# Constant-mask matmuls ahead of TensorE's first transposes, and every engine's order planned anew

### What is the reference?

```python
h = relu(layernorm(x)); x = x + L0(h, adj)   # 2 layers (0, 1): u = h h^T / sqrt(D); a = softmax(u) * adj, rows rescaled
                                              #   ctx = (a*upper) (h Wl^T) + diag(a) (h Ws^T) + (a*lower) (h Wr^T); relu(norm(ctx))
h = relu(layernorm(x)); x = x + L1(h, adj)   # layer 2: 12 heads, softmax over the neighbours
h = relu(layernorm(x)); x = x + L2(h, adj)   # 2 layers (3, 4): u from h Wleft^T and h Wright^T, one each side of the diagonal
h = relu(layernorm(x)); x = x + L3(h, adj)   # layer 5: 12 heads, adj as a bias on the scores, then Wo
```

### Which lines change?

A new kind of step, `wm`, waits for the masks and runs six fp16 matmuls, each 128 by 128 weights against 256 columns of the constant `m_ul`, into one PSUM bank that nobody reads. Nine of them stand at the head of TensorE's list (54 matmuls), a tenth ahead of `u/0.0.0`, one behind `sc0.2.0`, and one between `pv1.2.0` and `pv0.2.0`. All five lists are ordered anew, PSUM banks too; on the sync engine the first weights move ahead of three of the adj loads, and some small steps move between GpSimd and VectorE.

```diff
     "sync": (
-        "ldx.0.1 ldx/0.0.0 lda.0.1 ldx/1.0.0 ldt.0.3 ldw.0.0 lda.0.2 ldx.0.2 ldw.1.0 ldt.0.1 ldb.0.0 lda.0.0 ldw.2.0 "
+        "ldx.0.1 ldt.0.2 ldx/0.0.0 ldx/1.0.0 ldw.0.0 ldw.1.0 lda.0.2 lda.0.0 lda.0.1 ldx.0.2 ldb.0.0 ldw.2.0 ldr.0.0 "
...
     "tensor": (
-        "T/0.0.0@01 T/1.0.0@01 T.0.1@23 u/0.0.0@4 hl/0.0.0@56 u.0.1@2 u/1.0.0@4 hl/1.0.0@56 hl.0.1@01 hr.0.0@34 T.0.2@01 "
+        "wm.1.2@0 wm.2.1@0 wm.0.3@0 wm.2.0@0 wm.2.3@0 wm.2.2@0 wm.1.1@0 wm.0.2@0 wm.1.3@0 T/0.0.0@01 T.0.1@23 wm.1.0@4 "
+        "u/0.0.0@4 T/1.0.0@01 hl/0.0.0@56 u/1.0.0@4 u.0.1@0 hl/1.0.0@56 hl.0.1@12 hr.0.0@34 A.0.0@5 T.0.2@67 hs.0.0@12 "
...
-        "hr.1.3@01 hs.1.3@23 sc0.2.0@4567 T.2.1@01 sc1.2.0@4567 k.2.1@01 cx.1.3@45 q.2.1@23 v.2.0@01 T.2.2@45 v.2.1@23 "
-        "sc1.2.1@0145 q.2.2@67 sc0.2.1@0145 pv1.2.0@6 pv0.2.0@7 k.2.2@01 T.2.3@23 v.2.2@67 q.2.3@12 sc0.2.2@0345 T.3.0@67 "
+        "sc0.2.0@2347 wm.0.0@5 T.2.1@56 sc1.2.0@2347 k.2.1@56 cx.1.3@01 q.2.1@23 v.2.0@45 T.2.2@01 v.2.1@23 sc1.2.1@0145 "
+        "q.2.2@67 sc0.2.1@0145 pv1.2.0@6 wm.0.1@7 pv0.2.0@7 k.2.2@01 T.2.3@23 v.2.2@67 q.2.3@12 sc0.2.2@0345 T.3.0@67 "
...
     "scalar": (
-        "ln.0.1 ln/0.0.0 ln/1.0.0 Th/0.0.0 wh.0.0 Th/1.0.0 Th.0.1 wh.1.0 un.0.1 un.0.0 ue.0.0 ue.0.1 wh.2.0 rs.0.0 ln.0.2 "
+        "ln.0.1 ln/0.0.0 Th/0.0.0 wh.0.0 ln/1.0.0 Th.0.1 Th/1.0.0 wh.1.0 un.0.0 ue.0.0 un.0.1 ue.0.1 wh.2.0 ln.0.2 rs.0.0 "
...
         for b in banks:
-            last[b] = tuple((reader, s, p) for reader in readers_of(kind, s))
+            last[b] = () if kind == "wm" else tuple((reader, s, p) for reader in readers_of(kind, s))
...
-                if kind == "T":
+                if kind == "wm":
+
+                    pe.wait_ge(masks_ready, 4)
+                    for _ in range(6):
+                        nc.tensor.matmul(dst[:, 0:2 * P], m_ul[:, 0, :], m_ul[:, :, :].rearrange("p k i -> p (k i)"),
+                                         start=True, stop=True)
+                elif kind == "T":
```

More of the change, by code:

```diff
@@ L339, in build @@
         done = {kind: sem(f"{kind}_done") for kind in TOTAL if kind not in (
-            "ldx", "lda", "ldt", "ldw", "ldb", "ldr", "tr00", "tr01", "tr02", "tr10", "tr11", "tr12", "tt", "st0", "st1")}
+            "wm", "ldx", "lda", "ldt", "ldw", "ldb", "ldr", "tr00", "tr01", "tr02", "tr10", "tr11", "tr12", "tt", "st0", "st1")}
         x_loaded = [[sem(f"x_loaded{p}_{g}") for g in range(J)] for p in range(PAIRS)]
```

### What does the profiler show before the change?

The page is one execution under the profiler, slowest core; times in us unless marked ns, Lnnn a source line. Parts: engine busy times, 40 slices in busy tenths (PEclk is TensorE's granted clock), DMA queues, the critical chain, the costliest instruction groups (busy, mean ns, idle before and its releaser), DMA issues.

```text
span 359.7 us, 9314 instructions; the slowest of 8 cores (354.9 to 359.7 us)
## 1 busy us (share of the span) xinstructions
PE 325.7 (91%) x3584; PEld 242.6 (67%) x3584; DVE 309.8 (86%) x1008; ACT 243.5 (68%) x531; POOL 204.7 (57%) x206
## 2 busy tenths in 40 slices
PE   0999999999999798299999999999999898979696
PEld 0766677676577576178778888788878685857454
DVE  3799989998989999579897967755789999999995
ACT  3683876664465877489999653656546698999950
POOL 4029436376738995347666435314354667797770
PEclk9999999999999899679999999999999999999999
DMA  7994216101400036909687420010000009186994
GB/s 181 300 318 130 67 67 194 70 3 22 132 3 0 3 59 122 196 22 138 94 126 156 89 66 2 2 46 1 2 2 0 2 5 139 39 120 99 163 153 176
DMA packets 57645, 31.55 MB, mean 88 GB/s; under 512 B 51712, under 2 KB 54272, under 8 KB 57600
## 3 DMA queue, kind: packets, MB, share of 16 engines
q1 hardware_dynamic: 55152, 21.91, 32.1%
q10 hardware_dynamic: 2448, 9.05, 9.0%
HBM read 16.79 MB, written 1.57 MB: 51 GB/s over the span
## 4 chain that ended last, share of the span: by engine, by line
PE 64%; DVE 15%; ACT 7%; DMA 6%; POOL 4%; issue 3%; SPq 1%; DVEq 0%; ACTq 0%
PE psum L1148 19%; PE psum L1149 18%; PE psum L1150 18%; DMA eT<-e 4%; PE psum L1177 4%; ACT scores L1116 4%; PE psum L1223 4%; DVE scores L937 3%; POOL e L638 3%; DMA stage_w<-weights 2%; DVE w_lo L659 2%; ACT e L997 1%; DVE hT L772 1%; DVE abs_h L945 1%; DVE p_lo L723 1%
## 5 line engine op out<-in xcount | busy, mean ns | idle before, releaser
L1148 PE MATMUL psum<-w_hi,hT 128*128 128x384 f16 x264 | 86.3, 327 | 2.5 <-DVE max_h L937 1.4
L1149 PE MATMUL psum<-w_lo,hT 128*128 128x384 f16 x264 | 86.2, 327 | 0.0
L1150 PE MATMUL psum<-w_hi,hT 128*128 128x384 f16 x264 | 86.1, 326 | 0.0
L1148 PE MATMUL psum<-hT,w_hi 128*128 128x256 f16 x288 | 80.1, 278 | 1.9 <-DVE hT L772 1.5
L1149 PE MATMUL psum<-hT,w_hi 128*128 128x256 f16 x288 | 79.9, 278 | 0.0
L1150 PE MATMUL psum<-hT,w_lo 128*128 128x256 f16 x288 | 79.8, 277 | 0.0
L1116 ACT ACTIVATE scores<-scores,max_h 128x128 f32<-128x128 f32 x192 | 59.7, 389 | 1.1 <-DVE abs_h L945 1.0
L638 POOL TENSOR_TENSOR e<-scores,e 128x512 f16<-128x512 f32 x39 | 45.9, 1191 | 25.3 <-ACT e L997 19.1
L571 POOL TENSOR_TENSOR rstd<-sigma,power 128x2 f32<-128x2 f32 (+1 forms) x33 | 23.8, 724 | 32.2 <-DVE sigma L691 30.8
L1148 PEld LDWEIGHTS psum<-w_hi,hT 128*128 128x128 f16 x264 | 25.8, 98 | 19.1 <-DVE max_h L937 1.6
L1150 PEld LDWEIGHTS psum<-w_hi,hT 128*128 128x128 f16 x264 | 25.9, 98 | 17.2 <-issue 0.2
(11 more groups left out here) (128 smaller groups left out, 875.7 us busy)
## 6 DMA issues: line engine op xcount, KB each, us to landing
stage_w<-weights ACTq DMA_DIRECT2D x13, 576.0 KB, 4.3
stage_w<-weights SPq DMA_DIRECT2D x6, 576.0 KB, 8.7
out<-work SPq DMA_DIRECT2D x8, 192.0 KB, 2.0
x_cur<-x SPq DMA_DIRECT2D x3, 384.0 KB, 8.4
row<-rows SPq DMA_DIRECT2D x1, 960.0 KB, 12.2
eT<-e SPq DMA_TRANSPOSE x48, 3.9
row<-rows SPq DMA_DIRECT2D x1, 576.0 KB, 10.0
row<-rows ACTq DMA_DIRECT2D x1, 576.0 KB, 4.4
```

The lines of the kernel that those rows point to most:

```text
L1148: nc.tensor.matmul(dst, lhs[0], rhs[0], start=first, stop=False)
L1149: nc.tensor.matmul(dst, lhs[0], rhs[1], start=False, stop=False)
L1150: return nc.tensor.matmul(dst, lhs[1], rhs[0], start=False, stop=last)
```

### How long did it take before?

| what | before |
|---|---|
| median of 3 runs (lowest to highest) | 382.18 us (361.6 to 382.48) |
| the profiled execution's own time | 361.5 us |
| its span, slowest core (core 1) | 359.7 us |
| spans of the 8 cores | 354.9 to 359.7 us |
| mean granted TensorE clock of the cores | 0.981 to 0.990 |
| busy share PE / DVE / ACT / POOL | 91% / 86% / 68% / 57% |

### Did it help?

Slower: a run takes 0.9% more time than it did.

Over 20 executions of each, the changed kernel took 366.75 us in the median (362.85 to 411.0), and the kernel before 361.62 us (360.08 to 391.52). The ratio after to before is 1.009, 95% interval [1.006, 1.012]: about 3.3 us slower on 361.6. The profiled execution took 367.26 us.

The account below looks back on a forecast made before the run. TensorE was taken to bound the kernel over nearly the whole span. The profiled 361.5 us, plus 0.6 for the start, 1 for later fillers and zero for the orders, gave about 363 us, range 357 to 383.

Parts of the forecast that it names:

- The new orders: Whole kernel, all five lists: nothing in the profile rows prices them, so taken as zero, give or take 5 us.
- The leading matmuls: Start: 54 matmuls end at 11.3 us, 2.1 us behind the old first transpose; first projection near 15 us, 1.6 us later.
- Net +0.6 us for the start: Start: projection 1.6 us later, less about 1 us back from work off half clock or done before that projection.
- +1 us for the three later filler steps: Later fillers: each costs 0.66 us at full clock, 1.3 at half, where TensorE is not waiting; +1 us together.
- The wait behind the 10.42 us DMA transpose of layer 2: Layer 2: this wait and the half clock after it stay, as no filler stands inside the wait.
- the strongest way to faster: Layer 2: new order ends the 10.42 us transpose 5 us sooner, clock worth 3 more, giving 354 us; faster by over 2% 0.12.
- 363 us: Whole kernel: the sum 361.5 + 0.6 + 1, against the profiled execution; chance of staying within 2% 0.76.

### Why was the prediction close on the start and wrong about the new orders?

The main cause of the measured 0.9% is the new order of the five lists, with the small steps that move between engines, and not the filler matmuls. The new lists with all twelve filler steps taken out took 1.0078 of the time before [1.0044, 1.0113], 2.8 us, against 1.009 [1.006, 1.012] with them. The old lists with the nine leading filler steps put in front took 1.0024 [1.0000, 1.0047]. Taken as the mean over all cores, the first is 3.7 us longer than the kernel before and the second 1.8 us.

Point by point:

- *The new orders were taken as zero, give or take 5 us.* This is the step that failed. They cost 2.8 us on the slowest core and 3.7 us in the mean over the cores, in two places. The first is layers 0 and 1. There TensorE had no idle time from 15 to 90 us; on the slowest core it got 0.81 us of it before 45 us and 1.03 us up to 90 us, mostly at steps whose PSUM banks VectorE had still to read. With the old order kept up to the last part of layer 1 and the new one behind it, without fillers, the ratio was 1.0049 [1.0027, 1.0071], and TensorE reached the same work at 96.2 us instead of 98.7. The second is the last layer: with the new order there alone, the kernel took 1.0052 [1.0021, 1.0083], about 1.9 us. The traces show longer waits for the DMA transposes there (2.0 to 5.2 us on each core of the changed kernel, 0 to 2.2 before) and stretches of 3.4 or 6.8 us at half clock on 5 of its 8 cores, none before. Which of the two weighs more stays open.
- *The leading matmuls end at 11.3 us and the first projection starts near 15 us, 1.6 us late.* Right: on the slowest core the transposes started at 11.69 us and the projection at 15.20; the median over the cores was 14.6 against 13.3 us.
- *Net +0.6 us for the start.* Too small. It took 1 us of the late 1.6 us as coming back. With the nine leading steps on the old lists 1.1 us of 1.5 us was left near the end of layer 1, so 0.4 us came back, and the kernel took 0.9 us more on its slowest core and 1.8 us more in the mean over the cores. The later start also lengthened the wait of layer 2, which the prediction did not count. With the new lists the nine steps cannot be told from nothing (1.009 with all fillers, 1.0078 without), as the half clock that comes back without them, and the later waits of these lists, take back the earlier start: the first projection 1.2 us sooner, layer 1's end 0.3 us sooner.
- *+1 us for the three later filler steps, each 0.66 us where TensorE is not waiting.* Not seen: with these three alone the ratio was 1.0061 [1.0040, 1.0082], without any 1.0078. One of them stands where TensorE does wait, early in layer 2 at about 124 us, and there it also keeps the clock up: from 115 to 135 us the clock was 1.00 on seven of 8 cores with it, and 0.83 to 0.91 on all 8 without.
- *The wait behind the 10.42 us DMA transpose of layer 2, and the half clock after it, stay; the strongest way to faster is that they go.* They went. Beside those transposes the new lists issue one weight load instead of three; the transposes landed after 3.8 us in the median instead of 8.7, the clock from 135 to 165 us was 1.00 and not 0.83, and TensorE was busy for 25.25 us of these 30 instead of 21.17, on the slowest core of each. Without fillers the clock there was 1.00 too, so it is the order that did it; that it did so through the weight loads was not tried. The mechanism was named with 8 us (5 for the transpose, 3 for the clock), which gives 354 us off the 361.5 and 355 off the sum of 363. In the median over the cores the stretch around it gave back 1.1 us, and with no fillers the whole part between the end of layer 1 and the last layer took 169.6 us against 170.0 before.
- *363 us.* The sum stood 1.5 us over the profiled execution of 361.5 us, and so said "about the same"; set against the first median of 382.18 us it would have been a gain, and there was none. The measured loss is 3.3 us. That the sum comes within 2 us of the time so measured is partly luck: it has 1 us for later fillers that cost nothing, and nothing for orders that cost 2.8 us.

The rival that the fillers themselves cost the 3.3 us fell with the run that left them out. Their number still matters: with five leading steps instead of nine they ended by the time the transposes had their input, the first projection started at 13.03 us on the slowest core, and the ratio was 1.0049 [1.0014, 1.0084], the best of the kernels that keep the new lists whole. In the mean over the cores that is 1.6 us over the kernel before, against 3.2 us or more with nine leading steps and 3.7 us with no fillers. So a leading row of the right length won about 2 us, and the nine steps gave it away again.

### What carries over to other kernels?

When a change adds a small thing and replans everything, the replan is the larger change: price it first, by asking in which stretches the busiest engine has no idle time now, since a new order can only lose there. Work added to raise the clock should end when the real work's input arrives, not after it; behind that point it holds the real work up (24 matmuls more in the leading row put the first projection 1.3 us later). Filler work inside a wait cost nothing here, and kept the clock. A cured wait in the middle is worth what the later waits leave of it, so compare starts of steps at which both orders have done the same work, not single waits.

### What did the runs show of the hardware?

The time for which TensorE stayed at half clock after its first matmul differed widely between cores of one execution, 3.4 to 5.7 us: with the leading row starting at 3.19 to 3.21 us on all 8 cores of the changed kernel, the last half-clock step ended between 6.6 and 8.9 us. That alone spread the start of the transposes from 10.74 to 11.88 us. With the same row in front of the old lists it was 2.7 to 5.9 us. And DMA transposes landed late where bulk loads ran beside them: three weight loads of 576 KB in the same 16 us went with 6.8 to 8.7 us to landing for a transpose (median of each core), one with 3.6 to 4.2 us. No run changed the loads alone.
